# Gathering normed rows for the experts: the layer norm of gathered rows taken out of a one-core kernel

## The chip, the cores and the metric

The kernel runs on one core of a Trainium2 chip. The metric is the time of one execution on the device, in microseconds (us). It ran three times before the change: 702.73, 705.43 and 706.0, median 705.43. A further execution was taken with the hardware profiler; all rows below come from it.

## The reference, cut to what matters

Four blocks follow one another on 16 tiles of 128 tokens with 256 features (2048 tokens). Each adds its result to `x`, and each starts with a layer norm without weights.

```python
def _layernorm(x, axis=-1, eps=1e-05):
    m = jnp.mean(x, axis=axis, keepdims=True)
    v = jnp.var(x, axis=axis, keepdims=True)
    return (x - m) / jnp.sqrt(v + eps)
...
x = x + jnp.tanh(g_xattn[0]) * _L0_xattn_ref(_layernorm(x), ctx_1024, ...)
x = x + jnp.tanh(g_ffn[0])   * _L0_ffn_ref(_layernorm(x), ...)
x = x + jnp.tanh(g_xattn[1]) * _L1_xattn_ref(_layernorm(x), ctx_1024, ...)
x = x + jnp.tanh(g_ffn[1])   * _L1_ffn_ref(_layernorm(x), ...)
```

The last block is a mixture of 8 experts with top-1 routing. The reference computes all experts for all tokens and picks one row of each:

```python
logits = x_flat @ w_gate + b_gate
probs = jax.nn.softmax(logits, axis=-1)
route_p = jnp.max(probs, axis=-1)
route_idx = jnp.argmax(probs, axis=-1)
h = jax.nn.relu(jnp.einsum('nd,edm->enm', x_flat, W1) + b1[:, None, :])
y = jnp.einsum('enm,emd->end', h, W2) + b2[:, None, :]
out = y[route_idx, jnp.arange(n)] * route_p[:, None]
```

Here `x_flat` is the normed `x`. The residual that the block adds to is `x` without the norm. So for each token both are needed: the normed row for the experts, the plain row for the sum.

## The kernel before, in words

The kernel is written with one instruction stream for each engine and semaphores between them. There are four stages, A (first attention), B (first feed-forward block), C (second attention) and F (the experts). The helper `pipeline` runs a function `step(t, q, live)` for t = 0, 1, 2, ...; `q = t % 2` names the buffer of two, and `live` tells which parts of the step have a tile. Part k works on tile t - k. The order of the work on an engine is the order of the lines in its step functions; there is no planner.

**Stage C** has a depth of 8. What matters here are its last parts. POOL finishes `x` of a tile (L497, semaphore `c["x"]`, part 5). In part 6, DVE takes the statistics of that tile once more (`stats3`, L721 to L733), POOL makes scale and shift from them (L473 to L477), and ACT writes the normed tile into `xn3` (L1048, semaphore `d["xn"]`). In part 7, PE turns `xn3` (two 128x128 transposes, L1085), ACT copies the result to SBUF (L1014), PE multiplies it by the gate's weights (L1307) and DVE stores the logits (L773). On the SP queue, part 0 loads the context of a tile (L386), part 1 loads 2 x 512 KB of the experts' weights (L392), and part 7 stores the finished `x` of a tile in the DRAM tensor `tokens` (L397), which is counted by `d["kept"]`. On ACT, L1048 stands right behind the two copies of L1042, which wait for PE's product L1288.

**Between C and F** a chain of small DVE instructions and a few matmuls (L787 to L847) counts the tokens of each expert and deals them into slots. A slot is 128 rows that all go to one expert; there are 16 + 8 - 1 = 23 slots. The table `gather_of` has the token number of each row of each slot.

**Stage F** goes over the 23 slots; in DVE's step t the parts are:

- part 1 (slot t - 1): wait for the gathered rows, take their statistics (`ln_stats`, L338 to L342, L855 and L856)
- part 4 (slot t - 4): add the bias to W2's result from PSUM (L861)
- part 1: scale the gathered rows into `xn` (`ln_apply`, L346, called at L864), with `rstd` from POOL
- part 0 (slot t): copy the column of the row numbers of slot t to `index_in` (L866)
- part 4: copy `index_out` (L869), weigh the result and add the plain rows `rows_late` (L871)
- part 1: copy `index_late` (L875), copy the expert's W1 to one of two fixed places, 128x2048 (L878), then wait for PE's transposes and copy them from PSUM to `xT` (L881)

POOL's step t has: the power of `ve` for slot t - 1 (`ln_rstd`, L351, called at L521), the gather of slot t by `index_in` (L525, issued at L515), the scatter of slot t - 4 into `out` (L528), the gather of slot t - 2 by `index_late` (L536, issued at L515 also). Both gathers read `tokens`: the experts' input and the residual.

PE's step t has: W1 of slot t - 1 (L1345, 16 products of two records each), the two transposes of slot t (L1352, issued at L1085), W2 of slot t - 2 (L1359). The transposes wait for `f["xn"]`. ACT's step has the ReLU of slot t - 1 (L1071).

`held(engine, semaphore, value)` is a wait followed by an increment of a semaphore that nobody waits for, as an instruction of its own. `wait` and `wait_ge` are plain waits. `loads(t, q)` is the value that a buffer's DMA semaphore has once the load of tile t has landed.

Of the kernel before, what the change touches and what calls it, by code (L numbers as in the profile page):

```python
# [26 lines left out]
P = 128  # L27
# [51 lines left out]
def build(nc, x, ctxT, rows, cols, w0, wup, wdn, wq, keys, demb, uemb, wkv, wqc, woc,  # L79
# [13 lines left out]
    with ExitStack() as ctx:  # L93
        tokens = nc.dram_tensor("tokens", (T * P, D), F32, kind="Internal").ap()

        def sb(name, shape, dt=F32):
# [104 lines left out]
        res, at3 = carve(region3, at3, 2, D)  # L201
        xn3, at3 = carve(region3, at3, 2, D)
        assert at3 <= SCRATCH
        kexp, at2 = carve(region2, E * IC * D, 2, D)
# [31 lines left out]
        hTd, at3 = carve(region3, at3, 2, HID)  # L236
        rows_out, at3 = carve(region3, at3, 2, D)
        rows_late, at3 = carve(region3, at3, 2, D)
        below, at3 = carve(region3, at3, P)
        counted, at3 = carve(region3, at3, P)  # L240
# [77 lines left out]
        def sems(prefix, names):  # L318
            return {n: sem(f"{prefix}_{n}") for n in names.split()}
# [7 lines left out]
        routing = sem("routing")  # L327
        f = sems("f", "ix il ve rstd xn xT xTs h w1 hTa y yb yo tok")
        ln2_bn, ln2_ag = sem("ln2_bn"), sem("ln2_ag")
# [26 lines left out]
        def loads(t, q):  # L356

            return 8 * (t - q) + 16

        def x_at(t):  # L360
            return xs[:, tile_of(t)].rearrange("p a d -> p (a d)")
# [5 lines left out]
        def _(sp):  # L367
# [13 lines left out]
            def load_c(t, q, live):  # L381
                if 0 in live:
                    if isinstance(t, int):
                        sp.wait_ge(a["vw"], T)
                    wait(sp, c["kv"], t - 1)
                    sp.dma_start(ctxb[:, q], ctxT[tile_of(t)].rearrange("a p k n -> (a p) k n")).then_inc(ld_cc[q], 16)  # L386
                if 1 in live:

                    if isinstance(t, int):
                        sp.wait_ge(b["x"], T)  # L390
                    for dst, src, n in ((w1s, w1, E * KC // T), (w2s, w2, E * IC // T)):
                        sp.dma_start(dst.rearrange("p e k m -> p (e k) m")[:, bass.ds((t - 1) * n, n)],  # L392
                                     src.rearrange("p e k m -> p (e k) m")[:, bass.ds((t - 1) * n, n)])\
                          .then_inc(d["ld_w"], 16)
                if 7 in live:
                    sp.wait_ge(c["x"], t - 6)
                    sp.dma_start(tokens[bass.ds((t - 7) * P, P), :], x_at(t - 7)).then_inc(d["kept"], 16)  # L397
            assert E * KC % T == 0
            pipeline(sp, T, 8, load_c)


        @block.gpsimd
        def _(pool):
# [75 lines left out]
            def step_c(t, q, live):  # L479
# [22 lines left out]
                if 4 in live:  # L502
# [8 lines left out]
                               pattern=[[1, P]], channel_multiplier=-1).then_inc(d["below"], 1)  # L511
            pool.wait_ge(d["kept"], 16 * T)

            def gather(rows, index, q, done):
                pool.indirect_dma_start(out=rows[:, q], out_offset=None, in_=tokens,  # L515
                                        in_offset=bass.IndirectOffsetOnAxis(ap=index[:, q:q + 1], axis=0))\
                    .then_inc(done[q], 16)

            def step_f(t, q, live):
                if 1 in live:  # L520
                    ln_rstd(pool, 1 - q, t - 1, f["ve"], f["rstd"])  # L521
                if 0 in live:
                    held(pool, f["ix"], t + 1)
                    held(pool, f["xn"], t - 1)
                    gather(rows_in, index_in, q, ld_row)  # L525
                if 4 in live:
# [6 lines left out]
                if 2 in live:  # L533
                    held(pool, f["il"], t - 1)
                    held(pool, f["yo"], t - 3)
                    gather(rows_late, index_late, q, ld_late)  # L536
            pipeline(pool, SLOTS, 5, step_f)
# [5 lines left out]
        def _(dve):  # L543
# [307 lines left out]
            def step_f(t, q, live):  # L851

                r, u, s = 1 - q, t - 1, t - 4
                if 1 in live:
                    dve.wait_ge(ld_row[r], loads(u, r))  # L855
                    ln_stats(dve, rows_in[:, r], r, u + 3 * T, f["ve"])  # L856
                if 4 in live:
# [4 lines left out]
                                      ALU.add).then_inc(f["yb"], 1)  # L862
                if 1 in live:
                    ln_apply(dve, xn[:, r], rows_in[:, r], r, u, f["rstd"], f["xn"])  # L864
                if 0 in live:
# [24 lines left out]
        def _(act):  # L890
# [105 lines left out]
            def step_c(t, q, live):  # L996
# [47 lines left out]
                if 6 in live:  # L1044
                    s = t - 6
                    held(act, d["shift"], 2 * s + 2)
                    held(act, d["xT"], s - 1)
                    act.activation(xn3[:, q], x_at(s), ACT.Identity, bias=shift3[:, q:q + 1],  # L1048
                                   scale=rstd3[:, q:q + 1]).then_inc(d["xn"], 1)
# [29 lines left out]
        def _(pe):  # L1079
# [253 lines left out]
            def step_f(t, q, live):  # L1333
# [15 lines left out]
                if S0:  # L1349
                    pe.wait_ge(f["xn"], t + 1)  # L1350
                    wait(pe, f["xTs"], t)
                    transpose2(banks[0], xn[:, q], f["xT"])  # L1352
                if S2:
# [61 lines left out]
```

## Time and profile before

| | |
|---|---|
| three runs | 702.73, 705.43, 706.0 us |
| profiled execution | 705.3 us, its span 703.6 us |
| busy, share of the span | PE 90%, DVE 75%, POOL 63%, ACT 45% |
| stage F in the span | about 513 to the end |
| DMA issues of stage C | experts' weights 32 x 512 KB, context and `tokens` 128 KB for each tile |
| slots in stage F | 23 |

The span runs from the first to the last instruction that the profile holds; the execution takes 1.7 us more than the span. PE stands for TensorE's matmuls, PEld for its weight loads, DVE for VectorE, ACT for ScalarE, POOL for GpSimd, SPq for the DMA issues of SyncE. A busy share is an average over stages that have different limits, so the stretches are looked at one by one. A transpose, in the rows, is a matmul with the identity.

### The profile page before, as it was taken

Reading aid. Unit: us, or ns where it says so; the run is one execution under the profiler, and the core shown is the slowest. Engines: PE = TensorE matmul, PEld = TensorE weight load, DVE = VectorE, ACT = ScalarE, POOL = GpSimd, SP = SyncE. Lnnn points to the kernel's source line nnn. Section 1 sums busy time; section 2 is a strip of 40 time slices with the busy share of each in tenths; the row PEclk is TensorE's granted clock in tenths of the full one; section 3 lists DMA queues with packets and bytes.
Section 4 is the critical chain, followed back from the end, with each engine's and each line's share of the span. In section 5 each row is a group of like instructions: output and inputs, shape, how many; then the busy total and the mean of one; then the engine's idle time right before and its main releaser. Section 6 shows DMA issues by size and latency. Waiting matters only on the chain.

```text
span 703.6 us, 13259 instructions
## 1 busy us (share of the span) xinstructions
PE 631.4 (90%) x3588; PEld 524.7 (75%) x3589; DVE 528.4 (75%) x1387; ACT 319.9 (45%) x686; POOL 446.1 (63%) x460
## 2 busy tenths in 40 slices
PE   5799679999999999999889999995449999999993
PEld 5787446777777777776678888884448999999992
DVE  3587999999999999999836898986734545455441
ACT  2344455666666666665434555553012323323230
POOL 2111677999999999999752676767025565656551
PEclk9999889999999999999999999997559999999998
DMA  6623000000000000000007656540101111211110
GB/s 217 238 84 112 1 0 1 1 1 1 0 0 0 0 0 0 0 0 1 0 1 262 210 161 210 162 148 30 63 15 49 47 62 45 58 44 48 55 37 8
DMA packets 19729, 41.73 MB, mean 59 GB/s; under 512 B 4014, under 2 KB 12207, under 8 KB 19057
## 3 DMA queue, kind: packets, MB, share of 16 engines
q1 hardware_dynamic: 14400, 26.24, 11.5%
q0 software_dynamic: 3312, 8.13, 4.0%
q10 hardware_dynamic: 1984, 6.98, 2.8%
q8 instruction: 14, 0.23, 0.1%
q14 instruction: 19, 0.15, 0.1%
HBM read 37.14 MB, written 5.11 MB: 60 GB/s over the span
## 4 chain that ended last, share of the span: by engine, by line
PE 47%; DVE 26%; issue 16%; DMA 6%; POOL 2%; ACT 1%; DVEq 1%; SPq 0%; POOLq 0%; ACTq 0%
PE bank L1359 9%; DVE kept_dots L600 8%; DVE region L605 5%; PE table_dots L1345 5%; DMA region<-tokens,index_in 4%; PE kept_dots L1345 4%; PE table_dots L1203 3%; PE bank L1085 2%; PE kept_dots L1277 2%; PE bank L1137 2%; PE kept_dots L1279 2%; PE table_dots L1288 2%; PE bank L1257 2%; PE bank L1298 2%; PE bank L1266 2%
## 5 line engine op out<-in xcount | busy, mean ns | idle before, releaser
L436 POOL TENSOR_TENSOR region<-region 128x1024 f32<-128x1024 f32 x64 | 124.6, 1960 | 13.0 <-PE bank L1163 13.0
L351 POOL TENSOR_TENSOR rstd<-ve,neg_half 128x1 f32<-128x1 f32 x55 | 30.5, 554 | 100.4 <-DVE ve L342 100.3
L444 POOL TENSOR_TENSOR region<-region 128x1088 f32<-128x1088 f32 x32 | 82.1, 2567 | 11.4 <-ACT region L943 11.4
L943 ACT ACTIVATE region<-region,rz 128x1088 f32<-128x1088 f32 x64 | 76.5, 1199 | 19.3 <-DVE region L605 12.1
L1359 PE MATMUL bank<-region 128*128 x368 | 83.4, 380 | 0.8 <-DVE region L861 0.8
L600 DVE SCALAR_TENSOR_TENSOR kept_dots<-region,table_dots 128x1024 f32<-128x1024 f32 x64 | 81.6, 1275 | 1.7 <-issue 1.5
L1154 PEld LDWEIGHTS bank<-xT,region 128*128 128x128 f32 x512 | 65.1, 201 | 19.6 <-issue 9.5
L605 DVE TENSOR_TENSOR region<-kept_dots,region 128x1024 f32<-128x1024 f32 x64 | 77.3, 1208 | 0.0
L1154 PE MATMUL bank<-xT,region 128*128 128x128 f32 x512 | 66.1, 285 | 10.6 <-ACT region L949 7.4
L1359 PEld LDWEIGHTS bank<-region 128*128 128x128 f32 x368 | 68.1, 190 | 9.5 <-issue 1.2
L515 POOL DMA_INDIRECT region<-tokens,index_in x23 | 34.8, 1512 | 60.4 <-DVE region L871 38.2
L1071 ACT ACTIVATE region<-table_dots,region 128x128 f32<-128x128 f32 x96 | 27.4, 369 | 84.7 <-PE table_dots L1345 84.7
L1203 PE MATMUL table_dots<-region,xT 128*128 128x512 f32 x128 | 60.7, 618 | 5.1 <-DVE kept_dots L600 3.8
L1146 PE MATMUL bank<-region 128*128 128x256 f32 x256 | 61.9, 385 | 2.1 <-DVE xs L698 2.1
L1170 PE MATMUL bank<-region 128*128 128x256 f32 x256 | 57.9, 379 | 0.0
L1146 PEld LDWEIGHTS bank<-region 128*128 128x128 f32 x256 | 47.2, 194 | 8.0 <-DVE xs L698 2.7
L1170 PEld LDWEIGHTS bank<-region 128*128 128x128 f32 x256 | 47.4, 190 | 5.8
L955 ACT ACTIVATE region<-bank 128x512 f32<-128x512 f32 x32 | 19.1, 596 | 68.8 <-PE bank L1163 68.8
L1071 ACT ACTIVATE region<-kept_dots,region 128x128 f32<-128x128 f32 x88 | 25.2, 369 | 52.3 <-PE kept_dots L1345 52.3
L1203 PEld LDWEIGHTS table_dots<-region,xT 128*128 128x128 f32 x128 | 23.6, 195 | 32.6 <-issue 23.9
L1345 PEld LDWEIGHTS table_dots<-xT,region 128*128 128x128 f32 x384 | 46.0, 197 | 2.4 <-DVE xT L881 1.8
L1345 PE MATMUL table_dots<-xT,region 128*128 128x128 f32 x384 | 46.3, 280 | 1.4 <-DVE xT L881 1.4
(198 smaller groups left out, 1382.1 us busy)
## 6 DMA issues: line engine op xcount, KB each, us to landing
region<-in_w SPq DMA_DIRECT2D x32, 512.0 KB, 4.8
ctxb<-in_ctxT SPq DMA_DIRECT2D x32, 128.0 KB, 2.1
xs<-in_x SPq DMA_DIRECT2D x16, 128.0 KB, 2.1
tokens<-xs SPq DMA_DIRECT2D x16, 128.0 KB, 4.5
region<-in_demb ACTq DMA_DIRECT2D x1, 1024.0 KB, 4.9
region<-in_wup ACTq DMA_DIRECT2D x1, 1024.0 KB, 4.8
region<-in_wdn ACTq DMA_DIRECT2D x1, 1024.0 KB, 5.6
region<-in_uemb ACTq DMA_DIRECT2D x1, 1024.0 KB, 4.9
```

Source lines behind the costliest of these rows:

```text
L436: pool.tensor_tensor(score[:, r, h, 0:HID].rearrange("p (a b) -> p a b", b=NK), simE[:, r, h, 0:NX].unsqueeze(2).to_broadcast([P, NX, NK]) ...
L444: pool.tensor_tensor(score[:, q, h + 1], score[:, q, h], score[:, q, h + 1], ALU.add)\
L600: dve.scalar_tensor_tensor(out=kept_dots[:, :], in0=score[:, r, h, 0:HID], scalar=top[:, r, h, TOP - 1:TOP], in1=table_dots[:, :], op0=ALU ...
L605: dve.tensor_tensor(score[:, r, h, 0:HID], kept_dots[:, :], score[:, r, h, 0:HID], ALU.mult)\
L943: act.activation(score[:, q, h], score[:, q, h], ACT.Silu, scale=rz[:, q, h:h + 1])\
L1071: last = act.activation(hTd[:, r, m * P:(m + 1) * P], banks[2 + 2 * r + g][:, (m % 4) * P:(m % 4 + 1) * P], ACT.Relu, bias=b1s[:, bass.ds( ...
L1146: last = pe.matmul(y_b, hT[:, r, m * P:(m + 1) * P], wdns[:, m], start=(m == 0), stop=False)
L1154: last = pe.matmul(up_b[:, m * P:(m + 1) * P], wups[:, k, (4 * g + m) * P:(4 * g + m + 1) * P], xT[:, q, k], start=(k == 0), stop=(k == KC ...
L1170: last = pe.matmul(y_b, pickT[:, q, m * P:(m + 1) * P], uembs[:, m], start=False, stop=(m == IC - 1))
L1203: last = pe.matmul(banks[2 + g], xT[:, q, k], dembs[:, k, g * BANK:(g + 1) * BANK], start=(k == 0), stop=(k == KC - 1))
L1345: last = pe.matmul(banks[2 + 2 * r + g][:, m * P:(m + 1) * P], w1_slot[r][:, k, (4 * g + m) * P:(4 * g + m + 1) * P], xT[:, r, k], start=( ...
L1359: last = pe.matmul(banks[6][:, 0:D], hTd[:, q, m * P:(m + 1) * P], w2s[:, bass.ds(e, 1), m].rearrange("p a n -> p (a n)"), start=(m == 0), ...
```

## The change

Stage C also stores the normed tile in a second DRAM tensor, `normed`, from `xn3`. Stage F gathers the experts' input from `normed` and the residual from `tokens`, as before. The statistics, the power and the scaling of the gathered rows go from DVE and POOL, and PE turns `rows_in` itself. `xn3` moves to the place of `rows_late`. The waits change as follows:

- SP, stage C: a wait for `d["xn"]` and one more store for each tile
- ACT, stage C: a held wait, before it writes `xn3`, for the store of the tile two before
- POOL, ahead of stage F: two waits for all stores of `normed`
- POOL, stage F: the gather's held wait for `f["xn"]` becomes one for `f["xT"]` (PE's transposes of slot t - 2)
- PE, stage F: the plain wait for `f["xn"]` becomes a held wait for the gather's own semaphore `ld_row`
- DVE, stage F: no wait for `ld_row`

```diff
+        normed = nc.dram_tensor("normed", (T * P, D), F32, kind="Internal").ap()
...
-        xn3, at3 = carve(region3, at3, 2, D)
-        assert at3 <= SCRATCH
+        c_end = at3
...
+        assert c_end <= at3
         rows_late, at3 = carve(region3, at3, 2, D)
+        xn3 = rows_late
...
+        kept_n = [sem(f"kept_n{q}") for q in range(2)]
...
                 if 7 in live:
                     sp.wait_ge(c["x"], t - 6)
                     sp.dma_start(tokens[bass.ds((t - 7) * P, P), :], x_at(t - 7)).then_inc(d["kept"], 16)
+                    sp.wait_ge(d["xn"], t - 6)
+                    sp.dma_start(normed[bass.ds((t - 7) * P, P), :], xn3[:, 1 - q]).then_inc(kept_n[1 - q], 16)
...
             pool.wait_ge(d["kept"], 16 * T)
+            for q in range(2):
+                pool.wait_ge(kept_n[q], 8 * T)
...
-                if 1 in live:
-                    ln_rstd(pool, 1 - q, t - 1, f["ve"], f["rstd"])
                 if 0 in live:
                     held(pool, f["ix"], t + 1)
-                    held(pool, f["xn"], t - 1)
-                    gather(rows_in, index_in, q, ld_row)
+                    held(pool, f["xT"], t - 1)
+                    gather(rows_in, normed, index_in, q, ld_row)
...
-                if 1 in live:
-                    dve.wait_ge(ld_row[r], loads(u, r))
-                    ln_stats(dve, rows_in[:, r], r, u + 3 * T, f["ve"])
...
-                if 1 in live:
-                    ln_apply(dve, xn[:, r], rows_in[:, r], r, u, f["rstd"], f["xn"])
...
+                    held(act, kept_n[q], loads(s, q) - 16)
                     act.activation(xn3[:, q], x_at(s), ACT.Identity, bias=shift3[:, q:q + 1],
                                    scale=rstd3[:, q:q + 1]).then_inc(d["xn"], 1)
...
-                    pe.wait_ge(f["xn"], t + 1)
+                    held(pe, ld_row[q], loads(t, q))
                     wait(pe, f["xTs"], t)
-                    transpose2(banks[0], xn[:, q], f["xT"])
+                    transpose2(banks[0], rows_in[:, q], f["xT"])
```

## Rows read from the trace of the kernel before

**Rows 1.** Busy time by stretches of experts' stage: stretch, length, busy us (instructions), clock, DMA.

```profile
core 0: us, PE busy (x) PEld busy (x) DVE busy (x) ACT busy (x) POOL busy (x), PEclk, DMA share, GB/s
520.00:530.00 10.00, 7.63 (x53) 7.15 (x52) 4.42 (x10) 2.29 (x8) 4.71 (x4) 0.77 0.09 27
...
532.30:677.80 145.50, 145.15 (x1001) 136.70 (x1001) 74.22 (x220) 45.65 (x161) 83.08 (x79) 1.00 0.17 51
```

**Rows 2.** Chain of waits, experts' stage: start us, length us, what.

```profile
514.19 3.17 DMA region<-tokens,index_in
...
517.87 0.09 issue
...
520.36 3.63 DMA region<-tokens,index_in
...
532.31 0.44 PE bank L1085 x2
...
547.02 0.22 PE bank L1085 x2
547.24 3.46 PE bank L1359 x16
550.70 3.57 PE table_dots L1345 x32
```

**Rows 3.** Timeline, start of the experts' stage: start us, length us, engine, line, operation.

```profile
513.04 0.15 DVE L866 COPY index_in<-gather_of 128x1 int32<-128x1 int32 x1
514.19 1.23 POOL L515 DMA_INDIRECT region<-tokens,index_in  x1 [18.00 <-issue]
...
519.35 0.15 DVE L866 COPY index_in<-gather_of 128x1 int32<-128x1 int32 x1
...
519.58 0.66 PE L1085 MATMUL bank<-ident,xn 128*128 128x128 f32 x2 [7.19 <-DVE xn L346]
520.05 1.23 DVE L878 COPY region<-region 128x2048 f32 x1 [0.49 <-issue]
520.36 1.78 POOL L515 DMA_INDIRECT region<-tokens,index_in  x1 [1.38 <-DVE index_in L866]
521.19 0.42 DVE L881 COPY xT<-bank 128x256 f32<-128x256 f32 x1
...
521.67 5.17 PE L1345 MATMUL table_dots<-xT,region 128*128 128x128 f32 x32 [1.42 <-DVE xT L881]
...
528.01 3.84 PE L1345 MATMUL kept_dots<-xT,region 128*128 128x128 f32 x32 [0.95 <-DVE xT L881]
```

**Rows 4.** Granted clock in short stretches, PE alone (stretch, length, busy, clock, DMA).

```profile
524.00:525.00 1.00, 1.00 (x8) 0.75 0.00 0
```

**Rows 5.** Timeline, a gather issued while DVE copies W1.

```profile
646.77 1.23 DVE L878 COPY region<-region 128x2048 f32 x1 [0.32 <-PE kept_dots L1345]
646.88 1.99 POOL L515 DMA_INDIRECT region<-tokens,index_in  x1 [2.46 <-DVE region L871]
```

**Rows 6.** Timeline, second attention stage, the end of one tile's step.

```profile
442.10 0.66 ACT L1042 ACTIVATE region<-table_dots 128x257 f32<-128x257 f32 x2 [0.21 <-PE table_dots L1288]
...
442.65 0.60 ACT L1048 ACTIVATE region<-xs,shift,rstd 128x256 f32 x1
...
443.27 0.35 SPq L397 DMA_DIRECT2D tokens<-xs  x1
...
443.30 0.44 PE L1085 MATMUL bank<-ident,region 128*128 128x128 f32 x2
...
448.46 0.34 SPq L386 DMA_DIRECT2D ctxb<-in_ctxT  x1
...
449.72 0.60 ACT L1048 ACTIVATE region<-xs,shift,rstd 128x256 f32 x1
```

**Rows 7.** Timeline, last tile of the second attention stage.

```profile
492.33 0.19 POOL L477 TENSOR_TENSOR shift<-shift,rstd 128x1 f32<-128x1 f32 x1
492.72 0.60 ACT L1048 ACTIVATE region<-xs,shift,rstd 128x256 f32<-128x256 f32 x1 [2.30 <-POOL shift L477]
```

**Rows 8.** Stores to `tokens` (L397): landing times.

```profile
DMA to landing us min/median/max: 1.7/4.5/6.6
```

More of the change, by code:

```diff
@@ L327, in build @@
         routing = sem("routing")
-        f = sems("f", "ix il ve rstd xn xT xTs h w1 hTa y yb yo tok")
+        f = sems("f", "ix il xT xTs h w1 hTa y yb yo tok")
+        kept_n = [sem(f"kept_n{q}") for q in range(2)]
         ln2_bn, ln2_ag = sem("ln2_bn"), sem("ln2_ag")
@@ L512, in _, with gather @@
             pool.wait_ge(d["kept"], 16 * T)
-            def gather(rows, index, q, done):
-                pool.indirect_dma_start(out=rows[:, q], out_offset=None, in_=tokens,
+            for q in range(2):
+                pool.wait_ge(kept_n[q], 8 * T)
+            def gather(rows, table, index, q, done):
+                pool.indirect_dma_start(out=rows[:, q], out_offset=None, in_=table,
                                         in_offset=bass.IndirectOffsetOnAxis(ap=index[:, q:q + 1], axis=0))\
@@ L535, in step_f @@
                     held(pool, f["yo"], t - 3)
-                    gather(rows_late, index_late, q, ld_late)
+                    gather(rows_late, tokens, index_late, q, ld_late)
             pipeline(pool, SLOTS, 5, step_f)
```

## The prediction

> **What bounds the kernel now.** I first read the busy time in stretches, then the chain of waits, and then, instruction by instruction, the three places that the change touches: the start of the experts' stage, the second attention stage, and the last slots of the experts. Times are us from the start of the span unless a duration is meant. Slots are numbered 0 to 22; PE turns slot t (two transposes), multiplies it by W1 (32 records of L1345) and by W2 (16 records of L1359), in the order W1(t-1), turn(t), W2(t-2).
>
> From 532.3 to 677.8 PE is busy 145.15 of 145.50 us, at full clock [rows 1]. In the chain a slot costs 3.46 for W2, 3.57 for W1 and 0.22 for its turn, 7.25 together, and nothing stands between them [rows 2]. So the layer norm of the gathered rows, on DVE and POOL, is already covered there; all it can have cost is the missing 0.35 us. Before 532.3 it is otherwise: the chain goes through one gather after the other (3.17 us for slot 0, 3.63 for slot 1, a third for slot 2) [rows 2], and from 520 to 530 PE is busy 7.63 of 10 us at a mean clock of 0.77 [rows 1]. One after the other come: row 0 lands, is normed, index 1 is copied, gather 1 is issued, row 1 lands, is normed, and so on to slot 2, which PE turns at 532.31 [rows 2]. The reader is to see that this serial fill is what the change can shorten, and nearly only that.
>
> **Part 1, the start of the stage.** Both kernels copy index 0 at 513.04 and issue gather 0 at 514.19 [rows 3], if the stage before ends at the same time (part 2).
>
> Before, row 0 lands at 514.19 + 3.17 = 517.36, and turn(0) starts at 519.58: 2.22 us of statistics, POOL power and scaling. After, turn(0) waits for the landing alone. I give it 0.04, plus 0.09 for the semaphore increment that the new helper puts behind the wait: the "issue" piece of 0.09 between the statistics and their aggregation stands where that helper stands on DVE [rows 2].
>
> But DVE now does not wait for row 0, so it copies W1 of slot 0 (1.23 us) early. In the old kernel the copy begins 0.70 after the copy of index 1 (519.35 to 520.05) [rows 3]; after 513.1 that is 513.8 to 515.03, across gather 0's issue at 514.19. What such a meeting costs is in the rows: gather 1 was issued at 520.36 beside the copy of 520.05 to 521.28 and took 1.78 us on POOL and 3.63 to land, against 1.23 and 3.17 for gather 0, which had POOL to itself [rows 2, 3]. A gather issued 0.11 into the copy took 1.99 [rows 5]. In each pair the gather ends 0.86 or 0.87 after the copy does. So row 0 lands 0.46 later, at 517.82; bounds 0 (no meeting) and 0.76 (1.99 instead of 1.23).
>
> The Trainium skill (SBUF — State Buffer, "Who interferes with whom") says that a VectorE copy in its two-port mode holds a port pair that GpSimd needs for writing descriptors, and that the second to start is blocked until the first is through. By that rule, the trace agrees: the gathers end a fixed 0.87 us behind the copy; without it the sum below would be 0.46 larger.
>
> Then: turn(0) at 517.82 + 0.13 = 517.95, taking 0.66 as the cold turn of before does; the PSUM copy xT 0.05 later and 0.42 long, to 519.08; W1(0) starts at 519.13 instead of 521.67 (before, xT waited for the W1 copy until 521.28) [rows 3]. That is 2.54 earlier. W1(0) takes 5.17 if the clock comes up as long after its start as it did; its end is 524.30. Turn(1) needs row 1: gather 1 is issued behind gather 0, near 516.2, and lands near 520, so it is there. Turn(1) 0.22, xT 0.46, start 0.05: W1(1) at 525.03. Before, this step took 1.17 (526.84 to 528.01), because the W1 copy was in the way again; now 0.73. W1(1) takes 3.84 [rows 3], to 528.87, and turn(2) 0.22 behind it, to 529.09; before, the turn that PE had waited for took 0.44 from 532.31, to 532.75 [rows 2]. Row 2: its index is copied near 519.2, the gather is issued about 0.9 later and, at the 3.63 of gather 1, lands by 523.8, with 5 us of room. So nothing gates turn(2), and W2(0) starts 532.75 - 529.09 = **3.66 us** earlier. From there PE is the bound as before. What is late next is W2(0), which needs the ReLU of slot 0; it has the whole of W1(1) for that.
>
> The clock: it was half speed until about 524.5 and full after it, 2.8 us after W1(0) began [rows 4]. PE now starts sooner, and nothing in the trace says whether the clock follows it. If it rises as long after the start as before: 0. If it rises at the same absolute time: half speed until 524.5 does 5.37/7.14 = 0.75 of W1(0) (7.14 = 2 x 3.57), the rest takes 0.89, the end is 525.39 and the cost 1.09. The old kernel was insensitive to this, its gathers were later than PE. I take -0.60.
>
> **Part 2, the second attention stage.** Added: 16 stores of 128 KB on SP behind those of tokens, SP's wait for the normed rows, and one more held wait on ACT before it writes them.
>
> SP: it issues the tokens store at 443.27 for 0.35; ACT's row of the same tile ends at 442.65 + 0.60 = 443.25 [rows 6]. The new wait is met when SP reaches it. Behind it stands the next context load, and SP is idle until 448.46, so the store of 0.35 costs nothing. If ACT were some 4.5 us later that cover would be gone.
>
> ACT's wait for the store of two tiles ago: store issued near 443.7, buffer wanted again two periods of 7.07 (442.65 to 449.72) after 442.65, at 456.8 [rows 6]: 13.1 us. Stores land in 1.7 to 6.6 us [rows 8]. Free. The other half of the helper isn't surely free: PE's turn of the normed tile starts at 443.30, 0.05 behind ACT's end, so ACT is on the path here although PE shows as busy [rows 6]. The two held waits it has now hide behind the kv copy (442.10 + 0.66 = 442.76, the next starts at 442.65). A third costs up to 0.10: in the drain, two cost 0.20 from the end of POOL's shift (492.52) to ACT's start (492.72) [rows 7]. Ten tiles of steady state: 0 to 1.0; the last tile is on the chain for sure: 0.1. I take **-0.30** in all, nearer to the abutting rows. Behind that wait on ACT stands the scaling of the next result (L1000).
>
> POOL's two waits ahead of the stage: the last row is written by 493.32 [rows 7], stored by some 500.3 (0.35 and 6.6), and gather 0 goes out at 514.19. Free.
>
> **Part 3, steady state and end of the experts.** Gone per slot: four DVE instructions, one POOL power, all beside PE. New: PE's held wait, behind 32 matmuls already queued. Two waits there cost PE nothing now (3.57 and 0.22 stand edge to edge), so I take 0; bound 23 x 0.09 = 2.1. DVE no longer stands behind a late row, so the 0.35 us of [rows 1] goes: **+0.35**. Bounds 0 and 0.35.
>
> **Sum.** 3.66 - 0.60 - 0.30 + 0.35 = 3.1 us. The profiled execution took 705.3 (span 703.6, 1.7 around it), so 702.2. The median of the three runs shown is 705.43, 0.1 above, and their spread (702.73 to 706.0) is as large as the effect. What a measurement can tell is about 0.5%, 3.5 us: faster means under 701.8, slower over 708.9.
>
> **Rivals.**
> Clean fill: the clock follows PE at once, no W1 copy meets gather 0, nothing of the helpers shows. 3.66 + 0.46 + 0.35 = 4.5 us, 700.8. For it: ACT and PE rows abut today. Against: copy and gather 0 are both free at about 513.8 to 514.2.
>
> The gain is eaten in small change: PE's held wait is not hidden (2.1), or the clock rises at the old time (1.1) and ACT's wait shows in each tile (1.1). Gain 4.0 - 2.1 or 4.0 - 2.2: 703.4 or 703.5; with the clock late on top of PE's wait, 704.5. For it: 0.09 is real on DVE. Against: the queue of PE absorbs its present waits.
>
> Slower: the stores hold up ACT. The new stores queue behind 1 MB of expert weights per tile on the same SP queue. If a normed store takes over 13.1 us to land, ACT waits, PE with it, and each us beyond costs 0.5 us per tile (two buffers), 5 us over ten tiles. At 14.7 us: +8 - 3, so 710. Against: the slowest store needs 6.6, and the traffic grows by 128 KB on some 1.3 MB.
>
> The change not doing what it says: the fill would still be serial if gather 1 waited for something of slot 0. By the code it waits for its index and for turn(t-2) only, and DVE copies index 1 right behind index 0. It would leave some 705; I give it 0.02, within the eaten case.
>
> **How the numbers follow.** Forecast 0.50, with its own range 701.2 to 703.2 (clock 0 to 1.1, small waits). Clean fill 0.17. Eaten 0.26. Slower 0.07, its mechanism and what I haven't seen. The forecast lies partly under 701.8, some 0.23 of its 0.50: faster 0.40, same 0.53, slower 0.07. The range 700.4 to 704.7 leaves out the best of the clean fill, part of the eaten case, and the slow one.
>
> **What would show it.** Right: gather 1 issued within 2.5 us of gather 0; gather 0 taking 1.7 to 2.0 on POOL; turn(0) 0.1 to 0.2 behind its landing; W2(0) 2.6 to 3.7 earlier relative to gather 0's issue; a slot still 7.25; tiles in attention 7.07 to 7.15; gather 0 at 514 to 515. Wrong: a slot of 7.3 or more (PE's wait shows), a tile above 7.2 (ACT's), a clock that stays low past W1(0), or the stage starting over 1 us later.

## The result, and the profile after

The changed kernel took 702.84 us (median of 20 runs, 700.66 to 704.98), the kernel before 705.5 us (20 runs, 702.1 to 708.75). The ratio is 0.9962, 95% interval 0.9949 to 0.9975: 2.7 us less, 1.8 to 3.6. By the bound of 0.5% that the prediction set this is "no difference", by the interval it is a small gain.

The profiled execution of the changed kernel took 701.14, its span is 699.4, so 4.2 us less than the span before. Not all of that is the change. The last tile of the first feed-forward block, whose code is untouched, was finished 1.7 us earlier in this execution already (DVE's row at 369.62 instead of 371.31), and index 0 of the experts is copied 1.42 earlier. So I compare stretches with a common starting event, and not absolute times. "Index 0" below is the copy of slot 0's row numbers into `index_in`, "turn(t)" the two transposes of slot t.

The start of the experts' stage in the trace of the changed kernel (start us, length us, engine, line, operation; L522 is the gather, L1346 W1, L1360 W2, L1086 the turn):

```profile
511.62 0.22 DVE L866 COPY index_in<-gather_of 128x1 int32<-128x1 int32 x2
512.65 1.23 DVE L878 COPY region<-region 128x2048 f32 x1 [0.75 <-issue]
512.90 2.07 POOL L522 DMA_INDIRECT region<-normed,index_in  x1 [18.12 <-issue]
515.28 0.95 POOL L522 DMA_INDIRECT region<-normed,index_in  x1 [0.30 <-issue]
517.25 0.66 PE L1086 MATMUL bank<-ident,region 128*128 128x128 f32 x2 [6.27 <-DMA region<-normed,index_in]
...
518.42 6.02 PE L1346 MATMUL table_dots<-xT,region 128*128 128x128 f32 x32 [0.52 <-DVE xT L881]
...
525.18 3.84 PE L1346 MATMUL kept_dots<-xT,region 128*128 128x128 f32 x32 [0.52 <-DVE xT L881]
...
529.07 3.62 PE L1360 MATMUL bank<-region 128*128 x16
```

The chain of waits of the same kernel there (start us, length us, what):

```profile
512.90 4.10 DMA region<-normed,index_in
517.00 0.24 issue
...
518.42 6.02 PE table_dots L1346 x32
524.44 0.23 PE bank L1086 x2
...
525.18 3.84 PE kept_dots L1346 x32
529.01 0.22 PE bank L1086 x2
529.23 3.46 PE bank L1360 x16
532.69 3.57 PE table_dots L1346 x32
```

Against [rows 2, 3]: gather 1 goes out 2.38 us behind gather 0, where it was 6.17. Only one gather is left in the chain; turn(1) and turn(2) stand edge to edge behind W1. But the gather in the chain has grown from 3.17 to 4.10, and W1(0) takes 6.02 instead of 5.17. From index 0 to W2(0) it is 17.45 us (511.62 to 529.07); before it was 19.55, from 513.04 to W2's first row in the trace of before:

```profile
532.59 3.62 PE L1359 MATMUL bank<-region 128*128 x16
```

PE in the stretch of [rows 1], after:

```profile
532.30:677.80 145.50, 145.50 (x1006) 137.20 (x1005) 55.34 (x139) 45.77 (x160) 71.70 (x59) 1.00 0.17 50
```

The missing 0.35 us are gone. In the kernel before they stood ahead of the last turn, which waited for the norm of a late row:

```profile
677.77 0.44 PE L1085 MATMUL bank<-ident,xn 128*128 128x128 f32 x2 [0.34 <-DVE xn L346]
```

DVE has 55.34 us of work there instead of 74.22, and PE's share doesn't notice. The slot is 7.25 as before (529.23 + 3.46 + 3.57 + 0.22 = 536.48, the next W2).

The second attention stage after (the new store is L402, ACT's row L1049):

```profile
447.69 0.66 ACT L1042 ACTIVATE region<-table_dots 128x257 f32<-128x257 f32 x2 [0.21 <-PE table_dots L1289]
448.23 0.60 ACT L1049 ACTIVATE region<-xs,shift,rstd 128x256 f32 x1
...
448.88 0.44 PE L1086 MATMUL bank<-ident,region 128*128 128x128 f32 x2
449.30 0.35 SPq L402 DMA_DIRECT2D normed<-region  x1
```

ACT's row still abuts the copy in front of it: 0.54 from start to start, 0.55 in [rows 6]. The turn follows one tile period after 441.82: 7.06. The third held wait doesn't show there. In the last tile it does:

```profile
490.83 0.19 POOL L482 TENSOR_TENSOR shift<-shift,rstd 128x1 f32<-128x1 f32 x1
491.31 0.60 ACT L1049 ACTIVATE region<-xs,shift,rstd 128x256 f32<-128x256 f32 x1 [2.29 <-POOL shift L482]
```

0.29 us from POOL's end to ACT's start, 0.20 in [rows 7]: one increment costs 0.09 on ACT when nothing covers it. The two kernels of the next section that take the stores apart agree: 0.28 with the stores and waits alone, 0.20 without them.

### The profile page after: what moved, and what is told of

It is laid out like the page before. It is cut to its first block, busy times and chain, and to the rows that moved or that the text cites. A ratio compares the mean times of both kernels' runs of the same rounds, so it can differ in the third digit from the quotient of the medians.

```text
span 699.4 us, 13133 instructions
## 1 busy us (share of the span) xinstructions
PE 629.4 (90%) x3588; PEld 522.5 (75%) x3589; DVE 505.9 (72%) x1295; ACT 319.5 (46%) x686; POOL 432.8 (62%) x437
## 4 chain that ended last, share of the span: by engine, by line
PE 52%; DVE 27%; issue 14%; DMA 2%; POOL 2%; ACT 1%; DVEq 0%; SPq 0%; POOLq 0%; ACTq 0%
PE bank L1360 11%; DVE kept_dots L605 8%; PE table_dots L1346 6%; DVE region L610 6%; PE kept_dots L1346 6%; PE table_dots L1204 3%; PE bank L1086 2%; PE kept_dots L1278 2%; PE kept_dots L1280 2%; PE table_dots L1289 2%; PE bank L1258 2%; PE bank L1299 2%; PE bank L1267 2%; PE bank L1138 2%; PE bank L1171 1%
## 5 line engine op out<-in xcount | busy, mean ns | idle before, releaser
L441 POOL TENSOR_TENSOR region<-region 128x1024 f32<-128x1024 f32 x64 | 124.6, 1959 | 13.1 <-PE bank L1164 13.1
L522 POOL DMA_INDIRECT region<-normed,index_in x23 | 35.4, 1538 | 85.1 <-DVE region L871 59.4
L943 ACT ACTIVATE region<-region,rz 128x1088 f32<-128x1088 f32 x64 | 76.4, 1199 | 19.3 <-DVE region L610 12.1
L1360 PE MATMUL bank<-region 128*128 x368 | 83.3, 379 | 0.8 <-DVE region L863 0.8
L1155 PEld LDWEIGHTS bank<-xT,region 128*128 128x128 f32 x512 | 64.7, 199 | 19.6 <-issue 9.6
L1360 PEld LDWEIGHTS bank<-region 128*128 128x128 f32 x368 | 68.1, 190 | 9.5 <-issue 1.2
L354 POOL TENSOR_TENSOR rstd<-ve,neg_half 128x1 f32<-128x1 f32 x32 | 17.6, 549 | 80.7 <-DVE ve L345 80.7
L863 DVE TENSOR_TENSOR region<-bank,region 128x256 f32<-128x256 f32 x23 | 9.8, 425 | 76.8 <-PE bank L1360 76.8
L1346 PEld LDWEIGHTS table_dots<-xT,region 128*128 128x128 f32 x384 | 46.9, 200 | 1.5 <-DVE xT L881 0.9
```

The source lines that it names most:

```text
L441: pool.tensor_tensor(score[:, r, h, 0:HID].rearrange("p (a b) -> p a b", b=NK), simE[:, r, h, 0:NX].unsqueeze(2).to_broadcast([P, NX, NK]) ...
L943: act.activation(score[:, q, h], score[:, q, h], ACT.Silu, scale=rz[:, q, h:h + 1])\
L1155: last = pe.matmul(up_b[:, m * P:(m + 1) * P], wups[:, k, (4 * g + m) * P:(4 * g + m + 1) * P], xT[:, q, k], start=(k == 0), stop=(k == KC ...
L1346: last = pe.matmul(banks[2 + 2 * r + g][:, m * P:(m + 1) * P], w1_slot[r][:, k, (4 * g + m) * P:(4 * g + m + 1) * P], xT[:, r, k], start=( ...
L1360: last = pe.matmul(banks[6][:, 0:D], hTd[:, q, m * P:(m + 1) * P], w2s[:, bass.ds(e, 1), m].rearrange("p a n -> p (a n)"), start=(m == 0), ...
```

## The experiments

All ratios are to the kernel before, on the same chip, with 95% intervals. "Fill" is the time from the copy of index 0 to the first record of W2(0), "rest" from there to the end of the span; both are read from each kernel's profiled execution.

| kernel | ratio | index 0 to W1(0) | W1(0) takes | fill | rest |
|---|---|---|---|---|---|
| before | 1 | 8.63 | 5.17 | 19.55 | 171.01 |
| changed | 0.9962 (0.9949 to 0.9975) | 6.80 | 6.02 | 17.45 | 170.33 |
| store_only | 0.9999 (0.9979 to 1.0019) | 8.74 | 6.63 | 20.00 | 171.04 |
| no_store | 0.9940 (0.9920 to 0.9961) | 6.68 | 6.02 | 17.33 | 170.34 |
| serial | 0.9967 (0.9948 to 0.9986) | 7.23 | 5.68 | 17.55 | 170.34 |
| order_only | 0.9995 (0.9978 to 1.0012) | 8.58 | 5.32 | 18.53 | 170.38 |
| act_copy | 0.9952 (0.9931 to 0.9973) | 5.84 | 6.27 | 16.73 | 170.45 |
| pe_inc | 0.9954 (0.9933 to 0.9975) | 7.30 | 5.67 | 17.60 | 170.31 |
| stores4 | 0.9951 (0.9932 to 0.9969) | 6.70 | 5.88 | 17.21 | 170.33 |
| warm_fill | 0.9933 (0.9911 to 0.9956) | 7.56 | 3.84 | 16.03 | 170.38 |
| warm_route | 0.9904 (0.9883 to 0.9925) | 8.16 | 3.84 | 16.63 | 170.38 |
| both7 | 0.9875 (0.9853 to 0.9897) | 5.72 | 3.84 | 14.19 | 170.44 |
| before_warm | 1.0018 (0.9999 to 1.0038) | 8.62 | 3.84 | 20.53 | 170.82 |

`order_only` and `serial` change only waits and the order of instructions; the fillers write a PSUM bank that nobody reads. `no_store` leaves out the layer norm of the experts' input, so it doesn't compute the reference. Fill and rest come from one execution of each kernel, and W1(0), which is part of the fill, differs between them with the clock.

**The two halves of the change.** `store_only` is the kernel before with the stores, their waits and the new place of `xn3`:

```diff
+                    sp.wait_ge(d["xn"], t - 6)
+                    sp.dma_start(normed[bass.ds((t - 7) * P, P), :], xn3[:, 1 - q]).then_inc(kept_n[1 - q], 16)
...
+                    held(act, kept_n[q], loads(s, q) - 16)
```

> The kernel before, with the stores of the normed rows, SP's wait and ACT's held wait added, and the experts as they were (nobody reads the stored rows). Theory: 0.1 us slower than before, ratio 1.000, period of a tile 7.07. Rival (ACT's third held wait shows in each tile): +1.1, ratio 1.0016. Rival (the stores land late): more.

Measured 0.9999. `no_store` is the changed kernel without the stores and their waits. It gathers the plain rows, so its experts get rows without the norm:

```diff
-                    gather(rows_in, normed, index_in, q, ld_row)
+                    gather(rows_in, tokens, index_in, q, ld_row)
```

> Leaves out the layer norm of the experts' input: no normed stores, no waits for them, and the gather reads the plain rows. It is the experts' part of the change alone. Theory (stores and their waits cost 0.1 us, the ACT increment on the last tile): 702.7 where the changed kernel has 702.8, ratio 0.996, and ACT starts the last normed tile 0.20 instead of 0.29 us after POOL's shift. Rival (the stores slow the second attention stage by contention, or each tile by ACT's third held wait): 1 us or more below the changed kernel, tile period 7.0 instead of 7.07.

Measured 0.9940, fill 17.33, rest 170.34, both the changed kernel's within 0.12. Its ratio is lower than the changed kernel's, by 1.6 us where 0.1 was expected, but the intervals overlap, and `store_only` shows no cost of the stores (its interval allows up to 1.3 us). The gain is in stage F alone.

**Is it the order of the gathers?** `serial` puts one wait back at the head of DVE's step, so that index t is copied only after row t - 1 has landed; the norm stays out.

```diff
+                if 1 in live:
+                    held(dve, ld_row[r], loads(u, r))
```

> The changed kernel, but DVE waits for the gathered rows at the head of each step, as in the kernel before, and norms nothing. The fill is serial again while the layer norm stays out. Theory (the gain is the broken chain of gathers): index 1 is copied only after row 0 has landed, so most of the gain goes; three layer norms of some 2.0 us are still off the fill, of which the old overlap with W1 hid a part. Slot 2 is turned after three times index to landing (0.9 + 3.3) plus 0.5 each: about 13.5 us after index 0, against 19.7 before and 17.3 in the changed kernel, unless PE itself is later than that; then PE gates, and the ratio to before is within 0.001 of the changed kernel's 0.9962. Rival (what counts is the latency of the norm alone, the order is indifferent): the same as the changed kernel. Rival 2 (the order alone counts): ratio 1.000. Gather 0 should take 1.2 instead of 2.07 us on POOL here, as DVE's W1 copy waits for it, and land 3.2 us after its issue.

Measured 0.9967, fill 17.55: 0.1 us more than with the gathers side by side. The view is the timeline of `serial`:

```profile
513.91 0.15 DVE L868 COPY index_in<-gather_of 128x1 int32<-128x1 int32 x1
515.19 1.23 POOL L522 DMA_INDIRECT region<-normed,index_in  x1 [18.12 <-issue]
518.46 0.15 DVE L868 COPY index_in<-gather_of 128x1 int32<-128x1 int32 x1 [4.40 <-DMA region<-normed,index_in]
518.57 0.66 PE L1088 MATMUL bank<-ident,region 128*128 128x128 f32 x2 [5.31 <-DMA region<-normed,index_in]
519.48 1.40 POOL L522 DMA_INDIRECT region<-normed,index_in  x1 [3.05 <-DVE index_in L868]
...
521.14 5.68 PE L1348 MATMUL table_dots<-xT,region 128*128 128x128 f32 x32 [1.91 <-DVE xT L883]
...
526.66 0.38 PE L1088 MATMUL bank<-ident,region 128*128 128x128 f32 x2
```

The second index waits for the first row, as the prediction feared for a change that does not do what it says. Yet row 1 lands by 522.7, and PE can use it only at 526.66, when W1(0) ends. Turn(0) even comes sooner after index 0 (4.66 us) than in the changed kernel (5.63), since the W1 copy now stands behind gather 0's descriptors. There it is late for `xT` instead, and W1(0) starts 0.43 us later after index 0 than in the changed kernel. W1(0) took 0.34 less in this execution, by the clock, so with equal clocks `serial` would be 0.4 us behind and not 0.1. Both lie inside the intervals of the runs, and neither comes from the gathers: row 1 is there 3.9 us before PE wants it.

`order_only` is the counterpart: the kernel before, norm and all, with the index copied ahead of the wait and the gather issued ahead of POOL's power:

```diff
+                if 0 in live:
+                    dve.tensor_copy(index_in[:, q:q + 1], gather_of[:, bass.ds(t, 1)]).then_inc(f["ix"], 1)
                 if 1 in live:
                     dve.wait_ge(ld_row[r], loads(u, r))
...
                     gather(rows_in, index_in, q, ld_row)
+                if 1 in live:
+                    ln_rstd(pool, 1 - q, t - 1, f["ve"], f["rstd"])
```

> The kernel before, whose layer norm in the experts stays, with two lines moved: DVE copies the index of slot t before it waits for the rows of slot t-1, and POOL issues the gather before the power of slot t-1. Gathers 0 and 1 go out one behind the other. Theory after the first four runs (the fill of the changed kernel is bound by PE, and what it gained there is the 2.2 us of row 0's norm and the W1 copy that now comes early): index 0 to W1(0) stays at 8.6 us as before, turn(1) then follows W1(0) at once, and index 0 to W2(0) is 18.3 to 19.3 us where before has 19.55 and the changed kernel 17.45; from W2(0) to the end 170.4 instead of 171.0, since a row is no longer late in the last slots. In all 0.9 to 1.8 below before, ratio 0.998. Rival (the serial chain of gathers was the cost, as the prediction told it): 2.1 + 0.6 = 2.7 below, ratio 0.9962 like the changed kernel. Rival (nothing gained, the norm still gates each slot): 1.000.

```profile
514.19 0.22 DVE L855 COPY index_in<-gather_of 128x1 int32<-128x1 int32 x2
...
522.77 5.32 PE L1345 MATMUL table_dots<-xT,region 128*128 128x128 f32 x32 [1.42 <-DVE xT L881]
...
532.72 3.62 PE L1359 MATMUL bank<-region 128*128 x16
```

Measured 0.9995, where 0.998 was expected. In the trace the fill is 18.53, so 1.0 of the 2.1 us came, and the rest 170.38. The runs do not confirm it: the median is 0.6 below before's, and the interval runs from 1.6 below to 0.8 above, so it holds zero and the trace's 1.65 lies at its edge. By the traces, together: without the norm the order is worth 0.1 (0.4 with equal clocks), with the norm 1.0. The two causes cover one another, because PE is next in line for both.

**The W1 copy beside gather 0.** `act_copy` lets ACT make slot 0's copy:

```diff
+                    if not (isinstance(u, int) and u == 0):
                         dve.tensor_copy(w1_slot[r], w1s[:, bass.ds(e, 1)].rearrange("p a k m -> p (a k) m"))\
                            .then_inc(f["w1"], 1)
...
+                    if isinstance(s, int) and s == 0:
+                        act.activation(w1_slot[0], w1s[:, bass.ds(e, 1)].rearrange("p a k m -> p (a k) m"), ACT.Copy)\
+                            .then_inc(w1_first, 1)
```

> The changed kernel with the W1 copy of slot 0 on ACT instead of DVE. Theory (DVE's copy holds up the writing of gather 0's descriptors): gather 0 takes 1.2 instead of 2.07 us on POOL and lands 3.2 instead of 4.35 us after its issue; turn(0) starts 1.1 us earlier relative to index 0; W1(0) 1.1 earlier unless ACT's copy (about 1.8 us for 2048 columns) is late; total 0.6 to 1.1 below the changed kernel, less what a later clock takes. Rival (the landing is longer because gather 1 shares the queue with it): POOL's time falls but the landing stays 4.3, and the total too.

```profile
516.36 1.91 ACT L1072 ACTIVATE region<-region 128x2048 f32 x1 [16.31 <-PE bank L1331]
517.30 1.23 POOL L523 DMA_INDIRECT region<-normed,index_in  x1 [18.11 <-issue]
...
520.68 0.66 PE L1093 MATMUL bank<-ident,region 128*128 128x128 f32 x2 [5.30 <-DMA region<-normed,index_in]
```

Gather 0 takes 1.23 instead of 2.07 on POOL, and turn(0) starts 3.38 behind its issue instead of 4.35, with gather 1 right behind it as before. So the collision cost 0.97 us and the shared queue nothing; the rival falls. `serial` agrees: there gather 1 goes out only after row 0 has landed, and turn(0) starts 3.38 behind gather 0's issue as well. Ratio 0.9952: the trace's 0.7 us of fill is in the direction of the runs, but their interval holds zero too.

**The clock of W1(0).** `warm_fill` adds, ahead of PE's first step of stage F:

```diff
+            for _ in range(10):
+                pe.matmul(banks[7][:, 0:D], ident[:, :], w1s[:, 0, 0, 0:D], start=True, stop=True)
```

> The changed kernel with 10 matmuls of 128x256 on PE, whose result nobody reads, while gather 0 is on its way. Theory (W1(0) runs at 6.0 instead of 3.6 us because PE is at half clock when it starts): the clock is full when W1(0) begins, W1(0) takes 3.75, and the total is 2.2 below the changed kernel, ratio to before about 0.993; if the ten end later than row 0 lands, part of that is lost. Rival (W1(0) is slow for another reason, its weights being copied or the first use of its code): W1(0) stays at 6.

```profile
511.75 6.77 PE L1335 MATMUL bank<-region,ident 128*128 128x256 f32 x20 [0.71 <-issue]
...
518.36 0.38 PE L1086 MATMUL bank<-ident,region 128*128 128x128 f32 x2
...
519.25 3.84 PE L1349 MATMUL table_dots<-xT,region 128*128 128x128 f32 x32 [0.52 <-DVE xT L881]
```

W1(0) takes 3.84 (it took 6.02) and the ratio is 0.9933; its interval and the changed kernel's just overlap. The ten matmuls took 6.77 us and turn(0) had to wait for them until 6.67 after index 0, instead of 5.63, so 1.4 of the 2.2 us are left in the fill. `warm_route` has these ten, and adds 3 and 9 more ahead of the slot tables:

```diff
+            for _ in range(9):
+                pe.matmul(banks[7][:, 0:D], ident[:, :], w1s[:, 0, 0, 0:D], start=True, stop=True)
             for t in range(T):
                 pe.wait_ge(d["hot"], t + 1)
```

> As warm_fill, with 3 more such matmuls after the last logits and 9 after the rank products, so that the 32 products of the slot tables (7.06 us at half clock, DVE waits 3.36 us for their end) also run at full clock. Theory: they take 3.5 to 4 us and end with DVE's last column, 3.2 less on the chain, and W1(0) is warm too: 5 to 5.5 below the changed kernel, ratio 0.988. If the clock has not risen when the nine are through, they themselves delay the tables, up to 3 us. Rival (these products are bound by their weight loads, not by the clock): 7.06 stays, ratio 0.993 as in warm_fill.

Ratio 0.9904. PE alone in the trace of `warm_route` (stretch, length, busy, clock, DMA; a granted clock of 1.00 is 2.4 GHz, 0.50 is 1.2 GHz):

```profile
504.00:506.00 2.00, 0.93 (x6) 1.00 0.00 0
506.00:508.00 2.00, 2.00 (x18) 0.85 0.00 0
508.00:510.00 2.00, 2.00 (x12) 0.50 0.00 0
...
516.00:518.00 2.00, 2.00 (x7) 0.59 0.41 121
```

The table products start at full clock at 505.70, and the clock falls while they run: 128x46, back to back, PE busy all the time. They take 5.54 us instead of 7.06; 1.5 us of the expected 3.2 came. PE had also stood idle for 1.07 us just ahead of them, and no run tells whether the pause or the narrow products brought the clock down.

`before_warm` gives the ten matmuls of `warm_fill` to the kernel before.

> The kernel before (layer norm in the experts, serial gathers) with the 10 matmuls of 128x256 on PE while gather 0 is on its way. Theory (its fill is bound by gathers and norms, PE waits for them, so PE's clock is worth nothing there): W1(0) takes 3.75 instead of 5 to 6.6, index 0 to W2(0) stays at 19.3 to 19.6, total within 0.5 of before, ratio 1.000. The changed kernel gained 1.4 us in this stretch from the same filler. Rival (PE bounds the old fill as well): index 0 to W2(0) falls to 18 or less, ratio 0.997.

```profile
522.07 3.84 PE L1348 MATMUL table_dots<-xT,region 128*128 128x128 f32 x32 [1.22 <-DVE xT L881]
526.46 0.44 PE L1085 MATMUL bank<-ident,xn 128*128 128x128 f32 x2 [0.55 <-DVE xn L346]
528.35 5.47 PE L1348 MATMUL kept_dots<-xT,region 128*128 128x128 f32 x32 [1.45 <-DVE xT L881]
```

W1(0) is at full clock and 1.33 us shorter, and almost nothing comes of it: turn(1) waits for the norm of row 1, and W1(1) starts 14.90 us after index 0, where it was 14.97. Then PE has paused, the clock falls, and W1(1) takes 5.47. PE alone in the same trace (columns as above):

```profile
526.00:528.00 2.00, 0.44 (x2) 1.00 0.00 0
528.00:530.00 2.00, 1.65 (x10) 0.74 0.22 59
530.00:532.00 2.00, 2.00 (x11) 0.50 0.27 80
```

Fill 20.53, ratio 1.0018. I had expected 19.3 to 19.6 and not seen that the clock could be lost again. That PE doesn't bound the old fill is borne out as far as W1(1)'s start; behind it the slow W1(1) is what turn(2) waits for, so here PE bounds the last part.

**What hides.** `pe_inc` adds four semaphore increments on PE for each slot:

```diff
                     held(pe, ld_row[q], loads(t, q))
+                    for _ in range(4):
+                        pe.sem_inc(waits_taken, 1)
```

> The changed kernel with four more semaphore increments on PE behind the wait for the rows, in each of 23 slots. Theory (PE's queue hides what its sequencer does there): a slot stays at 7.25 and the total within 0.3 of the changed kernel. Rival (each costs 0.09 as on DVE): 7.6 per slot, +8 us, ratio 1.008.

```profile
565.28 3.46 PE bank L1362 x16
568.74 3.57 PE kept_dots L1346 x32
572.31 0.22 PE bank L1086 x2
572.52 3.46 PE bank L1362 x16
```

The chain of waits is edge to edge, 7.24 per slot, with five increments in it. Behind queued matmuls they cost nothing. At turn(0), where PE stands idle, they do show: it starts 4.84 us after gather 0's issue, for 4.35, so the four more cost 0.49. `stores4` stores each normed tile four times:

```diff
+                    for copy in spare:
+                        sp.dma_start(copy[bass.ds((t - 7) * P, P), :], xn3[:, 1 - q]).then_inc(kept_n[1 - q], 16)
```

> The changed kernel, in which SP stores each normed tile four times (three of them in tensors that nobody reads), and ACT waits for all four before it writes the buffer again. Theory (13.1 us of room for a store that lands in under 7): about 1.7 us more of store traffic a tile, nothing waits, a tile stays at 7.07, total within 0.5 of the changed kernel. Rival (the slower case of the prediction: the stores queue behind 1 MB of weights and hold up ACT): each us beyond 13.1 costs 0.5 us a tile; at 16 us, +14 us. A third way: SP's four issues (1.4 us) push its next context load back; it has 4.5 us of room, so nothing.

Ratio 0.9951, tile 7.07 (439.76 to 446.83 to 453.90 for the turn). A store of a normed tile lands in 5.4 us at most; in the changed kernel the slowest took 6.2.

**All together.** `both7` is the changed kernel with ACT's copy, the fillers ahead of the tables and 7 on the way to W1(0).

> The changed kernel with all three helps together: W1 of slot 0 copied by ACT, 3 and 9 matmuls of 128x256 on PE ahead of the slot tables, and 7 (not 10) while gather 0 is on its way. Theory (collision and clock are separate costs of the fill and add up): against the changed kernel 0.9 from the gather that lands sooner, 2.2 from W1(0) at full clock, 1.5 from the tables; index 0 to W2(0) about 14.6 us where the changed kernel has 17.45 and before 19.55; total 4 to 5 below the changed kernel, ratio to before 0.989. Rival (the clock hasn't risen when the shorter filler ends): W1(0) over 4.5 us, ratio 0.991 or more. Rival (ACT's copy of 1.9 us is late for W1(0) now that the rest is faster): W1(0) starts over 0.6 after turn(0) ends.

```profile
511.57 0.21 DVE L867 COPY index_in<-gather_of 128x1 int32<-128x1 int32 x2
511.63 4.92 PE L1347 MATMUL bank<-region,ident 128*128 128x256 f32 x14 [0.71 <-issue]
...
517.29 3.84 PE L1363 MATMUL table_dots<-xT,region 128*128 128x128 f32 x32 [0.52 <-DVE xT L883]
```

697.93 us, 0.9875 (0.9853 to 0.9897): fill 14.19. It beats both kernels and computes the whole reference. The costs add up, as the theory had it: against the changed kernel the traces give 3.26 us in the fill and 2.05 in the table products (5.01 for 7.06), and the two ratios differ by 6.1 us, uncertain by some 2.

## Why the prediction was right, and where not

The forecast was 702.2 and 3.1 us less; the runs say 702.84 and 2.7. The parts of the sum, each from an event that both traces have:

| term | predicted | measured |
|---|---|---|
| fill, clock as before | 3.66 | 2.95 |
| later clock | -0.60 | -0.85 |
| ACT's wait | -0.30 | -0.09 |
| end of the experts | +0.35 | +0.68 |
| sum | 3.1 | 2.7 |

The total is nearer than its terms. The first two gave 0.96 less than forecast, the last two 0.54 more, and that these cancel is luck.

**Fill.** The sizes of W1(1), the turns and the PSUM copies came as computed (0.74 from W1(0) to W1(1) for 0.73, 3.84 for W1(1)). The miss is ahead of turn(0): 5.63 us after index 0, for 4.91. It has three parts. Gather 0 was issued 1.28 after index 0, not 1.15: the two new waits of POOL, which I had costed at nothing, stand there (0.13). It is 1.28 in `store_only` too, which has these waits, and 1.17 in `no_store`, which hasn't. It took 4.10 to land, not 3.63: I took the collision's price from gather 1 of before, which was issued 0.31 into the copy, while gather 0 is issued 0.25 into it and is slower by itself (1.23 alone, 0.95 for the next); DVE's copy ends at 513.88 and POOL 1.09 later, not 0.87 (0.47). And PE started 0.25 behind the landing, not 0.13 (0.12). `act_copy` sets the collision at 0.97; my bounds of 0 and 0.76 were too narrow.

POOL's time for gather 0 went from 2.07 to 1.23 when the copy moved to ACT, whose row of 1.91 us ran beside it. This agrees with the Trainium skill (SBUF — State Buffer, "Who interferes with whom"), by which GpSimd's descriptor writing has to wait for a two-port copy on VectorE.

**The clock** rose 4.6 us after W1(0) began; before it was 2.8 [rows 4]. PE alone in the trace of the changed kernel:

```profile
521.00:523.00 2.00, 2.00 (x11) 0.50 0.40 100
523.00:524.00 1.00, 1.00 (x11) 0.99 0.18 62
```

In the nine traces without fillers W1(0) took between 5.17 and 6.63, and the trace of before had the shortest. The bound of 1.09 held here by luck, as it rested on the moment of one execution; `store_only` is 1.46 above before's 5.17. The runs spread with the clock as well: of the 20 of the changed kernel, the four with a mean clock of 0.959 took 700.66 to 701.98, the ten with 0.952 took 702.72 to 704.11. How much of that is W1(0) isn't shown, and the two profiled executions already differed by 1.7 us ahead of the experts.

**ACT's wait** hides in each tile but the last. **The end** gave 0.68 and not 0.35: PE's idle 0.35 ahead of the last turn, and 0.22 because a turn that PE waits for takes 0.44 in the chain and a queued one 0.22. I had used that very difference for turn(2) and forgot it here. 0.1 us is in neither.

**The reading of the fill** was right in its sum and wrong in its words. I called the serial chain of gathers "what the change can shorten, and nearly only that". `serial` keeps that chain and has the gain; the prediction had put that case at some 705, and it took 703.51. What the change took away is the 2.2 us of row 0's norm, and with the norms of rows 1 and 2 the reason for PE to wait; by the traces the order matters only as long as the norms are there (`order_only`). Of the 2.95 us, 0.91 lie ahead of turn(0), where the collision and the two waits ate the rest of row 0's norm. Another 0.92 lie between turn(0) and W1(0) and 0.43 between W1(0) and W1(1), where `xT` had stood behind the W1 copy, and 0.69 between W1(1) and W2(0), where turn(2) had waited for its norm. The working of the prediction followed PE step by step through these places and missed by 0.72 us only in the first, so its number came out near all the same.

**The signs.** Gather 1 followed within 2.5 us, the slot stayed at 7.25 and the tile at 7.06 (announced: 7.25, and 7.07 to 7.15). Gather 0 took 2.07 on POOL (announced: up to 2.0), turn(0) stood 0.25 behind the landing (0.2), W2(0) came 2.23 us earlier relative to gather 0's issue (2.6 at the least), and gather 0 was issued at 512.90, before 514, by the earlier start of this execution.

**Rivals.** The eaten gain needed PE's held wait to show, or ACT's in each tile on top of a late clock. `pe_inc` and the period of 7.06 rule out both waits, and only the clock's part came (0.85 of 1.1). The slower case needed stores that land later than 13.1 us: the slowest took 6.2, and with four times the stores 5.4. The clean fill fell by its collision and by the clock.

## What to carry to other kernels

When an engine bounds the steady state, work taken from the others is worth only what stood on the path at the start and the end, and that is read by following the bounding engine from its first instruction, not the chain of waits alone: the chain names one of several causes that cover each other. A change that frees an engine early lets its next instruction run early too; here DVE's freed copy met the one gather that everything waited for, and cost 0.97 us beside the 2.95 that were left. And where a stage starts after a pause of PE, idle PE time can be used to bring its clock up: together with the copy moved to ACT, matmuls that compute nothing were worth some 6 us more by the ratios (0.9875 against 0.9962), 5.3 by the traces, about twice what the change brought.

## What I had not expected

- The clock fell during 32 back-to-back matmuls of 128x46 at which PE shows as busy without a gap (0.85, then 0.50; the cause is open, as PE had paused for 1.07 us ahead of them). In the kernel before, where they began at half clock, it was 0.50 in every stretch from 506 to 512, all of them busy.
- Once up, the clock fell again between 528 and 530 in `before_warm`, after PE had stood idle for 0.55 and 1.45 us on the two sides of turn(1).
- On ACT a held wait costs 0.09 us when it stands at the end of a chain and nothing behind 0.66 us of running copies; on PE five increments cost nothing behind 32 matmuls, and four of them 0.49 us where PE stood idle.
